# Order of the first loads in a four-stage kernel: all context pieces first, six Hadamard pieces of the down weight beside the first tiles

**Profiler page.** One profiled execution on the slowest core, in us unless ns is written; L12 is line 12 of the kernel. 1 busy time (PEld: TensorE's weight loads), 2 busy tenths in 40 slices (PEclk: granted clock), 3 DMA queues, 4 the chain that ended last, 5 costly groups with the idle time before them and its releaser, 6 DMA issues.

```text
span 1256.9 us, 17870 instructions
## 1 busy us (share of the span) xinstructions
PE 1204.7 (96%) x5791; PEld 1012.7 (81%) x5792; DVE 673.6 (54%) x1231; ACT 453.4 (36%) x767; POOL 459.3 (37%) x397
## 2 busy tenths in 40 slices
PE   6799989999999999999999988998899999999998
PEld 6688868888888878888788877887688888888887
DVE  5655479766355665656455646868526333333331
ACT  3433343443234424343244327652122222222222
POOL 2232023000022210321233414353667537986665
PEclk9899999999999999999999999999899999999999
DMA  7842168755659955894786503125454525645553
GB/s 244 305 143 76 43 209 319 275 202 212 256 210 311 339 203 201 293 353 164 253 301 243 181 0 114 47 83 198 190 187 159 168 86 193 209 138 180 179 157 129
DMA packets 64955, 243.61 MB, mean 194 GB/s; under 512 B 8444, under 2 KB 10712, under 8 KB 51192
## 3 DMA queue, kind: packets, MB, share of 16 engines
q1 hardware_dynamic: 41144, 155.93, 33.9%
q0 software_dynamic: 23280, 86.55, 21.2%
q10 hardware_dynamic: 464, 0.27, 0.1%
HBM read 165.13 MB, written 77.59 MB: 193 GB/s over the span
## 4 chain that ended last, share of the span: by engine, by line
PE 82%; DVE 7%; issue 4%; ACT 3%; DMA 3%; POOL 1%; SPq 0%; ACTq 0%; DVEq 0%; POOLq 0%
PE bank L1281 25%; PE bank L1451 18%; PE bank L1307 12%; PE bank L1484 9%; PE bank L1219 4%; PE bank L1240 4%; PE bank L1414 2%; PE bank L1469 2%; PE bank L1262 1%; DMA xres<-in_ctx 1%; DMA wdn<-in_L_ffn_W_down 1%; POOL xs_sorted L824 1%; PE bank L1227 1%; PE bank L1197 1%; PE bank L1316 1%
## 5 line engine op out<-in xcount | busy, mean ns | idle before, releaser
L1281 PE MATMUL bank<-xTh,G 128*128 128x512 f32 x1024 | 272.6, 394 | 0.0
L1281 PEld LDWEIGHTS bank<-xTh,G 128*128 128x128 f32 x1024 | 190.8, 188 | 41.0 <-issue 2.4
L1451 PE MATMUL bank<-W,dxh 128*128 (+2 forms) x880 | 204.6, 373 | 13.5 <-DVE dmid L1942 7.9
L1451 PEld LDWEIGHTS bank<-W,dxh 128*128 128x128 f32 x880 | 161.8, 189 | 29.3 <-issue 15.8
L1307 PE MATMUL bank<-DN,bhh 128*128 128x512 f32 x512 | 158.0, 390 | 0.0
L1281 PE MATMUL bank<-xTl,G 128*128 128x512 f32 x512 | 137.1, 389 | 0.0
L1484 PE MATMUL bank<-W,dhh 128*128 (+1 forms) x440 | 126.9, 411 | 2.3 <-ACT dys L1103 2.1
L1795 DVE SCALAR_TENSOR_TENSOR bs<-bank,tab,bs 128x512 f32<-128x512 f32 x64 | 46.8, 732 | 146.8 <-PE bank L1281 146.8
L1940 DVE TENSOR_TENSOR dmid<-bank,dsg 128x384 f32<-128x384 f32 x55 | 30.5, 555 | 158.3 <-ACT dsg L1093 145.3
L1307 PEld LDWEIGHTS bank<-DN,bhh 128*128 128x128 f32 x512 | 96.1, 188 | 20.8 <-issue 1.0
L1281 PEld LDWEIGHTS bank<-xTl,G 128*128 128x128 f32 x512 | 96.1, 188 | 20.4
(11 more groups left out here) (296 smaller groups left out, 1963.0 us busy)
## 6 DMA issues: line engine op xcount, KB each, us to landing
G<-gate_up_split SPq DMA_DIRECT2D x48, 1024.0 KB, 7.1
DN<-down_split SPq DMA_DIRECT2D x24, 1024.0 KB, 4.9
gate_up_split<-G SPq DMA_DIRECT2D x16, 1024.0 KB, 6.3
wst<-in_L_ffn_w POOLq DMA_DIRECT2D x16, 896.0 KB, 5.6
y_all<-dys SPq DMA_DIRECT2D x55, 256.0 KB, 2.0
xs_sorted<-zero POOLq DMA_DIRECT2D x3, 3328.0 KB, 20.2
xsd<-xs_sorted SPq DMA_DIRECT2D x39, 256.0 KB
down_split<-DN SPq DMA_DIRECT2D x8, 1024.0 KB, 4.3
```

What stands on the lines that cost most here:

```text
L1281: mm = pe.matmul(bank[m][:, :], G[:, c % 2, f, h, m, i, :], a[b % 2][:, i, :], start=(n == 0), stop=(n == 3 * DC - 1))
L1451: mm = pe.matmul(bank[o][:, 0:width], a[par][:, k, :], w[:, bass.ds(slot, 1), at + k * step:at + k * step + width].rearrange("p a n -> p ( ...
```

**Timings so far.**

| what | value |
|---|---|
| median of 3 runs | 1248.07 us (1247.7 to 1249.19) |
| profiled execution, own time | 1258.69 us |
| its span in the profile | 1256.9 us |
| TensorE (PE) busy | 1204.7 us, 96% of the span |
| VectorE (DVE) busy | 673.6 us, 54% |
| ScalarE (ACT) busy | 453.4 us, 36% |
| chain that ended last | PE 82%, DVE 7%, issue 4%, ACT 3%, DMA 3% |
| mean DMA rate | 194 GB/s, 243.61 MB |

**Task.**

```
x = x + tanh(g_xattn[0]) * moe_by_token_id(layernorm(x), token_ids, ctx, ctx, ctx)
#   expert e of 4 (by token id): y = (silu(h @ ctx[e].T) * (h @ ctx[e].T)) @ ctx[e]
x = x + tanh(g_ffn[0]) * hadamard_ffn(layernorm(x))
#   fwht(x*SU_ug)/64 -> up, gate -> silu(gate)*up -> fwht(.*SU_dp)/64 -> W_down
x = x + tanh(g_xattn[1]) * wkv(layernorm(x), ctx)
x = x + tanh(g_ffn[1]) * top2_moe(layernorm(x))      # 8 experts and a shared one
```

**Modification.** All four context loads are issued first, ahead of any down weight; before, one stood first, one behind five down loads, and two waited for the first gather. `BESIDE` goes from 10 to 6: three down loads instead of five stand behind the context, and all six of their pieces come after the ranking products and before the first tile's turn; before, two of them stood ahead of the ranking products and two between the turns of tiles 0 and 1. ScalarE makes all 16 high halves before its first piece. VectorE makes five low halves ahead of tile 0's statistics instead of two, and six after tile 1's low part instead of ten. Behind the last tile stand six pieces instead of four, and four instead of two stand behind the turns of the second block. The last down load goes out beside the last row stores. GpSimd's first reciprocal root of the second block stands before the gather of row tile 4 and not behind it.

```diff
-        wdn_ring = place("wdn_ring", [P, 8, P], RING + 8 * KB)
-        wdn_lane = place("wdn_lane", [P, 8, P], DOWN + 8 * KB)
+        wdn_lane = place("wdn_lane", [P, 2, 8, P], DOWN + 8 * KB)
+        wdn_rows = place("wdn_rows", [P, 8, P], DOWN)
...
-        BESIDE = 10
+        BESIDE = 6
...
-            sp.dma_start(nat_at[0], ctx_v[:, 0, :, :]).then_inc(s_ctx[0], 16)
+            for e in range(E0):
+                sp.dma_start(nat_at[e], ctx_v[:, e, :, :]).then_inc(s_ctx[e], 16)
             for n in range(BESIDE // 2):
                 sp.dma_start(wdn_at[n], w_down[:, 8 * n:8 * n + 8, :]).then_inc(s_wdn[n], 16)
-            sp.dma_start(nat_at[1], ctx_v[:, 1, :, :]).then_inc(s_ctx[1], 16)
...
-            sp.wait_ge(s_xg[0], 16)
-            for e in range(2, E0):
-                sp.dma_start(nat_at[e], ctx_v[:, e, :, :]).then_inc(s_ctx[e], 16)
             sp.wait_ge(s_wl, E0 * DC)
-            sp.wait_ge(s_w16, 8)
+            sp.wait_ge(s_w16, BESIDE)
             sp.wait_ge(s_rank, 2)
-            for n in range(BESIDE // 2, 8):
+            for n in range(BESIDE // 2, 7):
...
             for t in range(NT0):
                 sp.wait_ge(s_y, t + 1)
+                if t == NT0 - 2:
+                    sp.wait_ge(s_xn, NT0)
+                    sp.dma_start(wdn_at[7], w_down[:, 56:64, :]).then_inc(s_wdn[1], 16)
...
-                    if i == (4 * q + 3 if q > 1 else 4 * q + 1):
+                    if i == (4 * q + 3 if q > 1 else 4 * q):
                         inv_std(q - 1, q - 1)
...
# ScalarE
-            for j in range(DC):
+            for j in range(E0 * DC):
                 w_high(j)
...
-            for n in range(4):
+            for n in range(BESIDE):
                 w16(n)
-            for n in range(4, 8):
-                w16(n)
-                w_high(n)
             x_high(0)
-            for n in range(8, BESIDE):
-                w16(n)
             x_high(1)
-            for j in range(2 * DC, E0 * DC):
-                w_high(j)
...
-            for n in range(BESIDE, 14):
+            for n in range(BESIDE, 12):
                 w16(n)
             for c in range(DC):
                 turn_high(0, c, 2 + c)
-            for n in range(14, 16):
+            for n in range(12, 16):
                 w16(n)
...
# TensorE (its pieces after the last tile change in the same way)
-            pe.wait_ge(s_ch, 16)
-            for n in range(2):
-                w16(n)
...
-            for n in range(2, 8):
+            pe.wait_ge(s_ch, 16)
+            for n in range(BESIDE):
                 w16(n)
             x_turn(0)
-            for n in range(8, BESIDE):
-                w16(n)
             x_turn(1)
...
# VectorE
-            for j in range(2, 4):
+            for j in range(2, 7):
                 w_low(j)
             x_stats(0)
-            w_low(4)
+            w_low(7)
             x_norm(0)
             x_stats(1)
             x_low(0)
             x_norm(1)
-            w_low(5)
+            w_low(8)
+            w_low(9)
             x_low(1)
-            for j in range(6, E0 * DC):
+            for j in range(10, E0 * DC):
                 w_low(j)
             x_stats(2)
```

More of the change, by code:

```diff
@@ L391, in program @@
         ctx_v = ctx.rearrange("e (k p) f -> p e k f", p=P)
-        wdn_at = [wdn[:, n, :, :] for n in range(2)] + [wn[m][:, :, :] for m in range(2)] + [wdn_ring[:, :, :]] + [
-            wdn[:, n, :, :] for n in range(2)] + [wdn_lane[:, :, :]]
+        wdn_at = [wdn[:, n, :, :] for n in range(2)] + [wn0[:, :, :]] + [wdn[:, n, :, :] for n in range(2)] + [
+            wdn_lane[:, n, :, :] for n in range(2)] + [wdn_rows[:, :, :]]
         wug_v = [w.rearrange("j p i c n -> j p (i c) n") for w in (w_gate, w_up)]
@@ L595, in _ @@
                                    zero[:, :].unsqueeze(1).broadcast_to([P, rest * DC, P])).then_inc(s_zeroed, 16)
-            pool.wait_ge(s_up, NT0)
             pool.wait_ge(s_slot, 2)
             n = pool.value_load(need0_i[0:1, 0:1], min_val=EARLY, max_val=NT0)
+            pool.wait_ge(s_up, NT0)
             pool.wait_ge(s_yst[0], (n + 1) // 2 * 16)
```

**After the run.** The kernel needs nearly the same time, 0.43% less.

| | before | after |
|---|---|---|
| median | 1248.63 us (6 runs, 1247.62 to 1250.02) | 1244.85 us (6 runs, 1243.37 to 1245.49) |
| ratio, 95% interval | | 0.9957 [0.9938, 0.9976] |
| profiled execution, own time | 1258.69 us | 1244.01 us |
| first gather issued | 20.62 us | 16.56 us |
| tile 2 turned | 42.20 us | 38.42 us |

The change makes the kernel faster by 3.8 us by the medians; the interval of the ratio puts it between 3.0 and 7.7 us. The two profiles differ by 14.6 us, which is too much: the profiled execution of before is itself about 10 us longer than its median.

What follows compares the result with a forecast made beforehand. With the context wait gone, the down pieces behind the context, then the vector queue, were to bound the start. Terms -1.7, -1.3 and +0.9 gave about -2 us: 1246.0 us, range 1241.5 to 1250.0.

Steps and rivals of the forecast that it cites:

- an earlier turn of tile 2: At the kernel's start: TensorE turns tile 2 near 40.5 us instead of 42.20, a gain of 1.7 us.
- TensorE's clock at the start: Around tile 2's turn: a shorter TensorE gap may keep the clock up, returning 2.5 to 3.2 us, counted at 1.3.
- a loss behind the last tile: Before the second stage's turns: six pieces instead of four, paced by ScalarE's copies, lose about 0.9 us.
- the change removes the context wait: At the start: all four context pieces land before about 20 us, ending the 12.08 us wait after the first gather.
- The work from tile 0's turn to tile 2's: At the start, VectorE's queue: two more turned tiles' work, eight low halves and tile 2's statistics, about 10.5 us.
- Tile 0's turn: At the start: six down pieces begin near 21 us behind the context, so tile 0 is turned at 29 to 31.
- a gap of about 4 us on TensorE: Ahead of tile 2's turn: TensorE's idle time shrinks from 7.3 to about 4 us.
- The other two pieces: Behind the last tile: two of the four moved pieces fit into the wait before the mixing; no loss counted.
- The delay of the last row store: Behind the last tile: the seventh pair delays the last row store, part of a slower case of 1250.5 us.
- the strongest way to slower: Start: down pieces late, wholly slow, tile 2 turned at 43 us; last row store delayed: 1250.5 us; slower 0.16.

**Why the prediction was right in the time and wrong in the reason.**

The forecast was 1246.0 us, -2 us, made of three terms: -1.7 for an earlier turn of tile 2, -1.3 for TensorE's clock at the start, +0.9 for a loss behind the last tile. The change measured 1244.85 us, -3.8 us (ratio 0.9957 [0.9938, 0.9976]). The time lay in the range, but that was partly luck: the step that was to bring the gain brought none.

**Main cause.** The gain comes from the ranking products no longer standing behind two pieces of down weight on TensorE, together with four pieces fewer at the start. Those products decide which rows are gathered, and the work on the tiles hangs on the first gather, which goes out at 16.56 us instead of 20.62. With the two pieces put back ahead of them the changed kernel took 1251.06 us, and the gather went out at 26.12 us. With ten pieces at the start again it took 1248.51 us. So beside the early context loads each of the two parts is needed. The ranking order alone, in the kernel before, gave 1247.08 us against 1249.56 (0.9984 [0.9973, 0.9996]). What fewer pieces would give alone, with everything else as before, no run shows.

**The step that failed: "the change removes the context wait", taken as the source of the gain.** In the kernel before, the last two context pieces were issued only after the first gather and landed 12 us later; the prediction let the change gain by ending this wait. The wait does go, but ending it isn't worth anything. With the context loads put back to their old places, and the rest of the change kept, the kernel took 1243.61 us, and the first products of the second block came at 177.59 us against 177.58. The 12 us wait returned, but it began 4 us earlier, since those loads are released by the first gather. The context first alone, in the kernel before, cost 6.6 us (1255.37 us against 1248.81): it pushes the down load back, the first two pieces wait for it, and the ranking products wait behind them. The prediction named the gather as what released the context loads, but it didn't follow the gather back to the ranking products, and their new place is not a term of its sum.

**Tile 2's turn: the time came out earlier, the gain is uncertain.** Forecast 40.5 us, measured 38.42. The work from tile 0's turn to tile 2's was put at 10.5 us and measured 10.43 (38.42 - 27.99). Tile 0's turn was put at 29 to 31 us and came at 27.99, because the first down load landed at about 20 us and TensorE did six pieces in 8.07 us. The gain is 3.78 us against the profile of before (42.20). In a second profile with the same start, of a kernel that differs only behind the last tile, tile 2 was turned at 39.80 us, and against that the gain is 1.38 us. The forecast was 1.7.

**The clock at the start: the size right, by luck.** Counted at 1.3 us. From tile 2's turn to the end of the last tile's products it is 120.18 us after and 121.36 before, 1.18 us less. But the reason was that a gap of about 4 us on TensorE, instead of 7.3, might keep the clock up. The gap came out at 2.12 us, and the clock was not kept up: the granted clock is 0.50 from 32 to 34 us, ahead of tile 2's turn, and again from 40 to 42. Tile 2's products began slow and recovered sooner (4.23 us against 5.27). The changed kernel with ten pieces at the start had a gap near the forecast one, 3.62 us; there they took 5.07 us, nearly as long as before.

**Behind the last tile: the sign isn't settled.** A loss of 0.9 us was forecast from the two pieces more ahead of the second block's turns. That loss is there, 0.82 us (7.27 against 6.45 us from the last tile to the turns). The other two pieces fit into the idle time ahead of the mixing, as forecast; what was missed is that this idle time could cost more than itself. In the profile of before the second block's eight mixing products follow 3.16 us of idle time and take 5.40 us; with the idle time filled they take 3.70. In sum this stretch is 0.9 us shorter (18.98 against 19.88 us). It isn't a sure gain. The gap of about 3.16 us was left with a slow mixing, 5.40 us, in the profile of before and in two other kernels with the old order behind the last tile and the context loaded first. But it was left with a fast one, 3.70 us, in the kernel with only the ranking products moved, where the whole stretch took 17.67 us. Against that one the new order loses 1.3 us.

**The delay of the last row store** did happen; the prediction had named it, a down load in the way of that store, as a part of the strongest way to slower. GpSimd's reciprocal root, which waits for that store, starts at 163.61 us, 4.2 us after the store's issue at 159.43 us, while the store in the chain before took 2.00 us. It cost nothing, because TensorE worked on pieces until 165.87 us.

**From the profiles to the time.** At the first products of the second block the profiles differ by 5.86 us, the medians by 3.8. The profile of before had the slower start; in the second profile with the same start the last tile ended at 161.36 us instead of 163.56. Against that one the change gains 2.76 us up to the last tile (161.36 - 158.60), and 3.7 us with the 0.9 us behind it where the mixing is slow. That agrees with the medians, but it rests on one profile of each kernel.

**What to carry to other kernels.**

When a load is the longest link of the chain, look at what released it before moving the load: here a short row of products stood behind unrelated work in an engine's queue, and moving it ahead of two pieces of that work was a part of the gain that issuing the load early was not. Work that only fills idle time should stand behind whatever decides the next loads, and what waits for a late transfer must never stand ahead of it. A change of several parts that comes out right should still be taken apart: one of these parts, the early loads, was worth nothing beside the others, and alone it cost 6.6 us.

**What the runs showed of the hardware.**

TensorE's pace at the start isn't told by the granted clock alone. In the kernel before, the ranking products took 3.25 us of the chain and the pair of pieces after them 3.76 us. A kernel that differs only behind the last tile has the same start, and in its profile they took 1.71 us and 2.03 us:

```profile
15.81 1.71 PE bank L1189 x16
...
17.35 2.03 PE L1167 MATMUL bank<-cst,wdn 128*128 128x128 f32 x16
```

The clock column, the third number from the end, reads 1.00 in both, here for the kernel before:

```profile
16.00:18.00 2.00, 2.00 (x12) 2.00 (x11) 0.00 (x0) 0.60 (x1) 0.00 (x0) 1.00 0.97 377
```

and here for the other, with 20 products in the same 2 us instead of 12:

```profile
16.00:18.00 2.00, 2.00 (x20) 2.00 (x20) 0.39 (x3) 0.44 (x1) 0.00 (x0) 1.00 0.98 380
```

So in these first microseconds the number of products in a stretch is the better witness, and with an equal start the first gather went out at 20.62 us in one profile and at 18.44 in the other. The Trainium skill ("TensorE: Matmul & The Clock Gate", Part 1) says that the default state is throttled and that activity releases it; the pace of the first pieces agrees with that, while the column doesn't show it.

After 3.15 or 3.16 us of idle time the same eight mixing products took 5.40 us in three kernels and 3.70 us in a fourth. In the profile of before the lower level, a mean of 0.52 of full in one stretch, came only while the products were already running. So a gap of this length may cost 1.7 us or nothing; what decides it, no run here shows.

In the fourth block of one profiled execution TensorE's products came singly, five of them behind about a microsecond of "issue", and a stretch that took 3.61 us in the other profile took 11.75 us. The cause is open. A profile's span should be laid beside the median before two spans are subtracted.
